# Eight block experts packed into a register word of TensorE, read once between the shared turns of a mixture of experts; bias columns built later

## The edit

`ETAB` now holds 6 words with 8 experts of 3 bits each (VectorE multiplies the numbers by powers of 8 and adds them up). TensorE loads two words after each of the first three shared turns and keeps the six in registers; `sorted_up` takes its block's expert out of a word by register arithmetic. `block_tables` is cut in two: `block_experts` stands where it stood, and `block_columns`, which builds `BT`, comes after the splits of the first two shared turns. The counts of the semaphore `route` move accordingly. The rest of the diff only writes the same slices differently.

```diff
-                def expert_of(weights, i, e):
-
-                    return weights[:, P * i:NE * CT][:, bass.ds(e, P)]
+                def expert_words(at):
+
+                    for w in range(at, at + 2):
+                        words.append(pe.value_load(ETAB[0:1, w:w + 1], min_val=0, max_val=SHARED ** FIELDS - 1))
+
+                def expert_at(j):
+
+                    word, low_bit = words[j // FIELDS], 3 * (j % FIELDS)
+                    field = (SHARED - 1) << low_bit
+                    if low_bit < 9:
+                        at = (word & field) * 2 ** (9 - low_bit)
+                    else:
+                        at = (word >> (low_bit - 9)) & ((SHARED - 1) * CT)
+                    return pe.snap(at, min_val=0, max_val=(SHARED - 1) * CT)
...
-                    e = pe.value_load(ETAB[0:1, j:j + 1], min_val=0, max_val=SHARED * CT)
+                    e = expert_at(j)
...
                     down(n)
+                    if n < LAST:
+                        pe.wait_ge(route, 4)
+                        expert_words(2 * n)
                 pe.wait_ge(gelu_done, NI * NC)
                 keep_awake(24, bank[0])
-                pe.wait_ge(route, 4)
                 sorted_transposes(0)
...
-                def block_tables():
+                def block_experts():
...
                     order(dve.tensor_tensor(T9, steps, from_, ALU.is_ge))
+                    order(dve.tensor_reduce(SMALL[:, 0:2 * BLOCKS].rearrange("p (h j) -> p h j", h=2), T9[:, :, :, 1:NE], AX.X, ALU.add))
+                    order(dve.memset(SMALL[:, 2 * BLOCKS:WORDS * FIELDS], 0.0))
+                    words = ids.rearrange("p (w f) -> p w f", w=WORDS)
+                    order(dve.scalar_tensor_tensor(out=words, in0=words, scalar=float(SHARED - 1), in1=powers,
+                                                   op0=ALU.min, op1=ALU.mult))
+                    order(dve.tensor_reduce(SMALL[:, 128:128 + WORDS], words, AX.X, ALU.add))
+                    dve.tensor_copy(ETAB[:], SMALL[:, 128:128 + WORDS]).then_inc(route, 1)
+
+                def block_columns():
+
                     order(dve.tensor_tensor(EB, T9[:, :, :, 0:SHARED], T9[:, :, :, 1:NE], ALU.subtract))
-                    order(dve.tensor_reduce(SMALL[:, 0:2 * BLOCKS].rearrange("p (h j) -> p h j", h=2), T9[:, :, :, 1:NE], AX.X, ALU.add))
-                    order(dve.tensor_scalar(ETAB[:], SMALL[:, 0:2 * BLOCKS], float(CT), None, ALU.mult))
...
                 positions()
-                block_tables()
+                block_experts()
                 split(0)
                 split(1)
+                block_columns()
                 combine(0)
                 routing_weights()
```

More of the change, by code:

```diff
@@ L105 @@
 STARTS = [BLOCKS * h + i for h, i, _ in GROUPS]
+FIELDS = 8
+WORDS = -(-2 * BLOCKS // FIELDS)
 RING = 3
@@ L300, in flamingo @@
         PS = sb("PS", [P, 2, 2, 4 + SHARED])
-        ETAB = sb("ETAB", [P, 2 * BLOCKS], I32)
+        ETAB = sb("ETAB", [P, WORDS], I32)
+        POWERS = sb("POWERS", [P, FIELDS])
         BT = sb("BT", [P, 2 * BLOCKS, NI + 2])
@@ L685, in _ @@
                     pool.wait_ge(moe_hi, 2 * e + i + 2)
-                    order(pool.tensor_scalar(raw[:, e, :], raw[:, e, :], SC[:, at + e:at + e + 1], 1.0, ALU.mult, ALU.mult))
-                    pool.tensor_tensor(lo[:, e, :], raw[:, e, :], hi[:, e, :], ALU.subtract).then_inc(moe_lo, 1)
+                    order(pool.tensor_scalar(raw[:, e], raw[:, e], SC[:, at + e:at + e + 1], 1.0, ALU.mult, ALU.mult))
+                    pool.tensor_tensor(lo[:, e], raw[:, e], hi[:, e], ALU.subtract).then_inc(moe_lo, 1)
                     if 2 * e + i < 2 * 8:
@@ L1120, in routing_transposes @@
                 def routing_transposes(c):
-                    pe.wait_ge(route, 5)
+                    pe.wait_ge(route, 6)
                     if c >= 1:
@@ L1144, in down @@
                         for i in range(NI):
-                            w = slice(P * i, P * (i + 1))
                             mm = product3(bank[4 + s][:, tok], GH[:, s, i, tok], GL[:, s, i, tok],
-                                          DNH[:, e, w], DNL[:, e, w], start=i == 0, stop=i == NI - 1)
+                                          DNH[:, e, P * i:P * (i + 1)], DNL[:, e, P * i:P * (i + 1)], start=i == 0, stop=i == NI - 1)
                     mm.then_inc(dn_mm, 1)
@@ L1184, in sorted_up @@
                     for n in range(NI):
-                        mm = product3(bank[j % RING][:, P * n:P * (n + 1)], expert_of(UPF, n, e), expert_of(ULF, n, e),
+                        wh, wl = (w[:, P * n:NE * CT][:, bass.ds(e, P)] for w in (UPF, ULF))
+                        mm = product3(bank[j % RING][:, P * n:P * (n + 1)], wh, wl,
                                       XST[:, q % RING, 0, tok], XST[:, q % RING, 1, tok])
@@ L1200, in sorted_down @@
                         mm = product3(bank[4 + q % 2][:, P * i:P * (i + 1)], GSH[:, j % RING, w], GSL[:, j % RING, w],
-                                      expert_of(DNF, n, e), expert_of(DLF, n, e), start=n == 0, stop=n == NI - 1)
+                                      DNF[:, P * n:NE * CT][:, bass.ds(e, P)], DLF[:, P * n:NE * CT][:, bass.ds(e, P)], start=n == 0, stop=n == NI - 1)
                     mm.then_inc(dn_mm, 1)
+                words = []
                 expert_transposes(3, bank[6])
@@ L1419, in expert_weights @@
                 dst, src, at = ((UPH, UPRAW, A_UP), (DNH, DNRAW, A_DN))[down]
-                act.activation(dst[:, e, :], src[:, e, :], ACT.Identity, scale=SC[:, at + e:at + e + 1]).then_inc(moe_hi, 1)
+                act.activation(dst[:, e], src[:, e], ACT.Identity, scale=SC[:, at + e:at + e + 1]).then_inc(moe_hi, 1)
             def hi_part(i, c, of):
@@ L1583, in experts @@
                         act.activation(SIG[:], LG[:], ACT.Sigmoid).then_inc(sig_done, 1)
-                act.wait_ge(route, 4)
+                act.wait_ge(route, 5)
                 sorted_hi(0)
@@ L2116, in positions @@
                     dve.tensor_copy(IDX[:], WK[:]).then_inc(route, 1)
-                def block_tables():
+                def block_experts():
                     steps = bank[6][:, P + 16:P + 16 + BLOCKS].rearrange("p (h j e) -> p h j e", h=1, e=1).to_broadcast((P, 2, BLOCKS, NE))
                     from_ = PS[:, 1, :, 3:4 + SHARED].rearrange("p h (o e) -> p h o e", o=1).to_broadcast((P, 2, BLOCKS, NE))
+                    ids = SMALL[:, 0:WORDS * FIELDS]
+                    powers = POWERS[:].rearrange("p (o f) -> p o f", o=1).to_broadcast((P, WORDS, FIELDS))
                     order(dve.tensor_tensor(T9, steps, from_, ALU.is_ge))
+                    order(dve.tensor_reduce(SMALL[:, 0:2 * BLOCKS].rearrange("p (h j) -> p h j", h=2), T9[:, :, :, 1:NE], AX.X, ALU.add))
[6 more added lines that the diff above has]
+                def block_columns():
                     order(dve.tensor_tensor(EB, T9[:, :, :, 0:SHARED], T9[:, :, :, 1:NE], ALU.subtract))
-                    order(dve.tensor_reduce(SMALL[:, 0:2 * BLOCKS].rearrange("p (h j) -> p h j", h=2), T9[:, :, :, 1:NE], AX.X, ALU.add))
-                    order(dve.tensor_scalar(ETAB[:], SMALL[:, 0:2 * BLOCKS], float(CT), None, ALU.mult))
                     each_of = EXPERTS[:, 0:SHARED, :].rearrange("p e (o i) -> p o i e", o=1).to_broadcast((P, BLOCKS, NI + 2, SHARED))
@@ L2135, in block_tables @@
                     ins.then_inc(route, 1)
-                    dve.wait_ge(route, 4)
+                    dve.wait_ge(route, 5)
                 def routing_weights():
@@ L2153, in routing_weights @@
                     ins.then_inc(route, 1)
-                    dve.wait_ge(route, 5)
+                    dve.wait_ge(route, 6)
                 def split(n):
@@ L2196, in experts @@
                 lo_part(1, 3, bank[6])
+                for f in range(FIELDS):
+                    order(dve.memset(POWERS[:, f:f + 1], float(SHARED ** f)))
                 router_logits()
```

## The computation

```python
scores = jax.nn.sigmoid(xf @ gate_w + bias)
top_scores, top_idx = jax.lax.top_k(scores, K)              # K = 2 of E = 8
...
up = jnp.einsum('th,ehi->tei', xf, up_w) + up_b             # H = 128, I = 512
hact = jax.nn.gelu(up, approximate=False)
eo = jnp.einsum('tei,eih->teh', hact, down_w) + down_b
combined = jnp.einsum('teh,te->th', eo * 0.1, w)
shared = (jax.nn.gelu(xf @ sw_up + sb_up, approximate=False) @ sw_down + sb_down) * 0.1
out = (shared + combined).reshape(b, s, h)
out = out / (jnp.max(jnp.abs(out), axis=-1, keepdims=True) + 1e-06)
```

## The kernel as it stood

| what | value |
| --- | --- |
| time, median of 3 runs | 863.74 us |
| the profiled execution: its time, its span | 864.7 us, 863.0 us |
| busy share: TensorE, VectorE, ScalarE, GpSimd | 74%, 73%, 52%, 36% |
| sorted blocks, 255 to 275 us: TensorE, VectorE, ScalarE busy | 17.00, 10.35, 11.81 us of 20 |
| 335 to 355 us (last sorted blocks, updates beside them): the same | 16.55, 17.53, 9.10 us of 20 |
| register loads of `ETAB` | 46, the first starts at 214.5 us, the last at 354.6 |

### Profiler output for the unedited kernel

How to read it: one execution, slowest core, us unless ns; L and a number is a source line. 1 busy time by engine, 2 the same in 40 slices (tenths; PEclk the granted TensorE clock), 3 DMA queues, 4 the chain that set the end, 5 groups by cost and what they waited for, 6 DMA issues and landing times. The chain is left out here.

```text
span 863.0 us, 21738 instructions
## 1 busy us (share of the span) xinstructions
PE 637.4 (74%) x7951; PEld 487.5 (56%) x7951; DVE 634.0 (73%) x1646; ACT 445.1 (52%) x895; POOL 310.2 (36%) x396
## 2 busy tenths in 40 slices
PE   0578897629788888668877977799988506588882
PEld 0356686416566666556756756688874205267661
DVE  5888877695445547779887556776768997778977
ACT  2346696344455654425554663366555644166661
POOL 4650199057300150062565573333320200244333
PEclk9999999759999998769898999999999857689995
DMA  6586352102111130141531002133201000222201
GB/s 240 139 256 167 91 152 70 25 22 89 39 47 51 54 90 14 44 110 45 161 99 51 9 18 65 22 91 91 63 4 25 0 0 1 73 57 70 55 4 50
DMA packets 106840, 59.40 MB, mean 69 GB/s; under 512 B 75529, under 2 KB 102066, under 8 KB 106354
## 3 DMA queue, kind: packets, MB, share of 16 engines
q1 hardware_dynamic: 97186, 44.51, 18.5%
q0 software_dynamic: 9552, 13.50, 5.7%
HBM read 38.92 MB, written 24.78 MB: 74 GB/s over the span
## 5 line engine op out<-in xcount | busy, mean ns | idle before, releaser
L1500 ACT ACTIVATE PR<-bank 128x512 f32<-128x512 f32 x256 | 151.4, 593 | 140.8 <-PE bank L957 79.6
L1930 DVE TENSOR_REDUCE NM<-bank 128x4 f32<-128x512 f32 x256 | 173.6, 681 | 52.4 <-PE bank L884 49.4
L955 PE MATMUL bank<-SQ,SK 128*128 128x128 f16 x1024 | 136.3, 225 | 19.1 <-DVE NHL L163 18.3
L884 PE MATMUL bank<-SK,SQ 128*128 128x128 f16 x1024 | 116.2, 230 | 21.6 <-DVE NM L1930 9.5
L825 PE MATMUL bank<-REGION 128*128 128x128 f16 (+1 forms) x432 | 97.9, 234 | 45.1 <-DVE REGION L163 24.0
L786 POOL DMA_DIRECT2D SQ<-NMR x128 | 69.6, 546 | 126.1 <-DVE NMR L163 115.5
L884 PEld LDWEIGHTS bank<-SK,SQ 128*128 128x128 f16 x1024 | 83.4, 104 | 47.5 <-issue 13.0
L955 PEld LDWEIGHTS bank<-SQ,SK 128*128 128x128 f16 x1024 | 94.9, 101 | 23.5 <-DVE NHL L163 20.4
L826 PE MATMUL bank<-REGION 128*128 128x128 f16 (+1 forms) x432 | 96.7, 232 | 0.1
L827 PE MATMUL bank<-REGION 128*128 128x128 f16 (+1 forms) x432 | 96.7, 231 | 0.0
L971 PE MATMUL bank<-PR,VAF 128*32 128x128 f32 x2048 | 85.8, 286 | 11.8 <-DVE X L1960 11.0
(11 more groups left out here) (363 smaller groups left out, 1542.7 us busy)
## 6 DMA issues: line engine op xcount, KB each, us to landing
SK<-kscr SPq DMA_DIRECT2D x64, 128.0 KB, 2.5
SQ<-qscr SPq DMA_DIRECT2D x232, 32.0 KB, 2.2
kscr<-PJH SPq DMA_DIRECT2D x32, 128.0 KB, 2.4
qscr<-PJH SPq DMA_DIRECT2D x32, 128.0 KB, 2.1
xsort<-q_const_in POOLq DMA_DIRECT2D x16, 184.0 KB, 2.8
REGION<-xsort SPq DMA_DIRECT2D x10, 256.0 KB, 3.2
ysort<-REGION SPq DMA_DIRECT2D x10, 256.0 KB, 2.4
REGION<-up_w_in SPq DMA_DIRECT2D x3, 768.0 KB, 5.5
```

The costliest lines, as they stand in the source:

```text
L884: mm = pe.matmul(dst[:, cols], SQ[:, slot, j, cols], SK[:, slot, cols], start=L != 2, stop=True)
L955: mm = pe.matmul(dst[:, cols], SK[:, slot, cols], SQ[:, slot, j, cols], start=L != 2, stop=L in NEAR)
L1500: act.activation(PR[:, m % 4, :], bank[2 + m % 2][:], ACT.Exp, scale=float(DK) ** -0.5).then_inc(exp_done, 1)
L1930: ins = dve.tensor_reduce(to, bank[n % 2][:].rearrange("p (g t) -> p g t", g=NG), AX.X, ALU.max, negate=True)
```

## Expected

The prediction took TensorE to bound the sorted blocks, with gaps mostly from its own sequencer. 863.7 us less 10 for the blocks' loads and 1 for the shared turns gave 852.7 us, range 846 to 860.

## On the chip

Change in run time: -2.4%.

The kernel takes 842.85 us (median of 4 runs, 840.4 to 845.21) where the kernel before takes 863.53 us in the same comparison: 20.7 us less, ratio 0.9757 with a 95% interval of 0.9719 to 0.9795.

The account below looks back on a forecast made before the run.

Parts of the forecast that it names:

- Most gaps come from TensorE's own sequencer: Sorted blocks: most gaps between groups of 12 matmuls are sequencer time; 0.63 us idle ahead of `sorted_up`, 0.16 ahead of `sorted_down`.
- The change takes 0.30 us out of each block and leaves arithmetic like the operation there now: Sorted blocks: the load's 0.30 us goes, register arithmetic like today's stays; over 46 blocks 14 us at most.
- Not all of it comes home, 36 blocks at 0.27 us, 10 us: Sorted blocks: waits for ScalarE's copies show, the last eight or so gain little; 36 blocks at 0.27 us, 10 us.
- bound by a busy TensorE with gaps in it: Sorted blocks, from 215 to some 335 us: TensorE bounds them, busy 17.00 of 20 us in 255 to 275 us.
- The ten blocks beside the updates, where VectorE was said to be busy: End of sorted blocks: the last eight or so run beside the updates, VectorE busy 17.53 of 20 us; not counted as gaining.
- The shared turns give 1 us, as VectorE has the same work: Shared turns: 6.8 us of column building moves behind two splits; VectorE gains only its 2.18 us wait less six loads, 1 us.
- Slower by unpacking, 872 us: Sorted blocks: unpacking outlasts the load, some 0.2 us more in each of 46, kernel 872 us; chance of slower 0.05.

## Review

### Why the prediction had the right mechanism and half the size

**The main cause.** The kernel went from 863.5 to 842.9 us because 46 register loads of TensorE left the sorted blocks. With the packed words alone, and the bias columns where they stood, it took 845.3 us. A load cost its block 0.302 us, its register operation 0.151 and its check 0.018, together 0.47 us, and by that much TensorE stood still longer ahead of the up products than ahead of the down products (0.63 against 0.16 us). The unpacking that replaces it costs 53 ns per block. The balance of these durations is 0.42 us, and the blocks became 0.434 us shorter (2.979 to 2.545 us):

```profile
224.10 0.50 DVE L2190 TENSOR_SCALAR REGION<-REGION,BT 128x512 f16<-128x512 f32 x1 [0.72 <-ACT REGION L1566]
...
325.39 0.48 DVE L2190 TENSOR_SCALAR REGION<-REGION,BT 128x512 f16<-128x512 f32 x1 [1.68 <-ACT REGION L1566]
```

These are the splits of the second and the 36th block before the change, 101.29 us apart. The same two after it, 86.52 us apart:

```profile
220.44 0.49 DVE L2217 TENSOR_SCALAR REGION<-REGION,BT 128x512 f16<-128x512 f32 x1 [0.30 <-ACT REGION L1583]
...
306.96 0.48 DVE L2217 TENSOR_SCALAR REGION<-REGION,BT 128x512 f16<-128x512 f32 x1 [0.82 <-ACT REGION L1583]
```

The durations leave out the time between two instructions of the sequencer. From the start of a load to the start of the instruction behind its check the trace before has 0.65 us (median of 46), and the `ALU_OP`s of the change take 0.15 us a block from start to start. So the sequencer was freed of some 0.50 us a block, of which 0.434 came home, and the close match of 0.42 and 0.434 is in part luck.

**"Most gaps come from TensorE's own sequencer": right.** In 225 to 315 us 8.3 of TensorE's 13.3 us of waits had no other engine behind them. The gap of 0.63 us ahead of the up products exceeded the 0.16 us ahead of the down products by just the load with what hangs on it. Moving each load half a block ahead moved the idle time (0.65 us, now ahead of the down products) and gained nothing per block, 2.979 us; and register arithmetic that reads no memory, 0.22 us a block put into the unpacking, cost 8.5 us over the change.

**"The change takes 0.30 us out of each block and leaves arithmetic like the operation there now": the term that was sized wrong.** The 0.15 us operation and the check belong to the load and left with it. What the unpacking needs is an operation or two of 36 ns. The rows had the whole 0.47 us in view; the prediction kept a third of it without a row that said so. It took 0.30 us out of a block, where 0.42 left by the durations and the block became 0.434 shorter.

**"Not all of it comes home, 36 blocks at 0.27 us, 10 us": the 36 about held, the 0.27 did not.** From the first block's split to the 36th's the change gained 15.5 us, 0.44 us a block. The prediction took the blocks to be bound by a busy TensorE with gaps in it, and marked 0.30 down to 0.27 for waits that a shorter period would show. But even the dense part was paced by the sequencer: a group of three products took 0.25 us there and 0.17 us with experts fixed at build time, which took the kernel to 826.4 us. Waits for splits did appear (3.4 us in 225 to 315 us, where there had been 0.2), but held back little, and the 4.8 us of waits put down to ScalarE went. The ten blocks beside the updates, where VectorE was said to be busy, gained 1.7 us (37.16 to 35.44), and eight of the ten took the same time as before within 0.02 us, so there the prediction was right. Of the 1.7 us, 1.3 are one wait of VectorE for ScalarE's copy of a projection (`PJ`), 1.59 us before, 0.28 after:

```profile
354.65 0.69 DVE L1743 TENSOR_TENSOR PJL<-PJ,PJH 128x512 f16<-128x512 f32 x1 [1.59 <-ACT PJ L1405]
...
334.49 0.69 DVE L1760 TENSOR_TENSOR PJL<-PJ,PJH 128x512 f16<-128x512 f32 x1 [0.28 <-ACT PJ L1422]
```

All blocks together gave 17.2 us, where 10 were counted.

**"The shared turns give 1 us, as VectorE has the same work": wrong.** They gave 3.0 us (the copy ahead of the first sorted split starts at 217.64 before, 214.57 after). The prediction saw one wait of VectorE go, 2.18 us. But with the first down products at 184.19 instead of 191.64 us, the up products behind them started at 189.05 instead of 196.22, and ScalarE's GELUs of the third and fourth turn with them. So VectorE's three waits for ScalarE in the last turn went too, 0.64 + 0.53 + 0.53 us, against one new wait of 0.90: 2.18 + 1.70 - 0.90 = 2.98 us. With the columns moved alone the same copy starts at 214.62 us.

**"Slower by unpacking, 872 us": did not happen.** The unpacking is 53 ns a block, against 471 ns for the load.

### What to carry to other kernels

Where an engine's instructions take addresses from registers, add up its sequencer's own instructions per iteration from the trace, and compare the sum with the idle time and with the pace of the same instructions at fixed addresses. Here the pace was slower (0.25 us for three products against 0.17), so the sequencer was the bound, and register time taken away there came back for the most part: 0.42 us by the durations (some 0.50 with the time between instructions) taken out of a block shortened it by 0.434, and 0.22 us by the durations put in lengthened it by 0.196. Many small values packed into one word, loaded ahead of the loop, were worth 17.9 us here, where a load moved half a block ahead gained nothing. Work moved off the first link of a chain across three engines is to be followed through the other two before its gain is put at one wait.

### What the runs showed of the hardware that had not been expected

The register loads of TensorE's sequencer were not hidden behind the matmuls. A load's 0.30 us shows on the sequencer's row, the products on the engine's, and a block took 2.97 us with the load ahead of its up products, 2.98 us with the load half a block sooner, and 2.545 us with the change.

Addresses from registers took more of the sequencer's time than the loads did. These are the register operations of the change behind its 1104 sorted products:

```profile
L828 PEldq FUSED_REGOPS  x368: 42/46/51, 215.4 to 344.5; - x184
...
L829 PEldq FUSED_REGOPS  x184: 46/46/46, 219.7 to 344.6; - x184
L830 PEldq FUSED_REGOPS  x184: 46/46/51, 215.5 to 336.6; - x184
```

736 in 46 blocks are 16 a block, 16 x 46 ns = 0.74 us of the 2.545 us that a block still takes, where a load with its register operation and check took 0.47. Without them and the unpacking a block takes 2.167 us, and TensorE waits for the splits (13.5 us in 225 to 295 us).
